# One 64-column product for queries and keys of the convolutional attention layer, spread by more PSUM copies

### What is the reference?

```python
w = jnp.einsum('oi,bihw->bohw', Wa, inputs)          # Wa is 192 x 256
query = w[:, :hc].reshape(bs, hc, height * width)     # hc = 32
key_ = w[:, hc:2 * hc].reshape(bs, hc, -1)
value = w[:, 2 * hc:].reshape(bs, c // 2, -1)
s = jnp.einsum('bcn,bcm->bnm', query, key_)
attn = jax.nn.softmax(s, axis=2)
y = jnp.einsum('bcm,bnm->bcn', value, attn)
o = jnp.einsum('oi,bihw->bohw', Wo, y.reshape(bs, c // 2, height, width)) * gamma[0] + inputs
```

### What was edited?

One product of 64 columns (32 query and 32 key columns that lie side by side in the weight array) replaces the two products of 96 columns, for each half of the positions. The three copies are no longer made by TensorE. ScalarE writes the high parts in three copies of 32 rows, from PSUM. VectorE writes the second high block of Q from the first, in SBUF, and both low blocks. Keys now have the low part in block 0 in both halves; before it was in block 1 for the first half. The durations that the scheduler assumes are changed, and every group of maxima waits for both pieces.

```diff
-    "direct": [("pe", 1.64), ("act", 0.8)], "direct_lo": [("dve", 0.83)], ...
+    "direct": [("pe", 1.64), ("act", 1.9)], "direct_lo": [("dve", 1.9)], ...
...
-PIECE_ORDER_1 = [(0, 0), (1, 0), (1, 1), (0, 1)]
...
-        for s, i in PIECE_ORDER_1:
-            step(("direct", s, i), queue="projections")
-            step(("direct_lo", s, i), ("direct", s, i))
-            ready[s, i] = ("direct_lo", s, i)
+        for i in range(NQ):
+            step(("direct", i), queue="projections")
+            step(("direct_lo", i), ("direct", i))
+            ready[0, i] = ready[1, i] = ("direct_lo", i)
...
-                for s, i in [(1, 0), (1, 1)] + [(0, i) for i in halves]:
-                    pe.wait_ge(*taken(("direct", s, i)))
+                for i in range(NQ):
+                    pe.wait_ge(*taken(("direct", i)))
...
-                    act.activation((Q, K)[s][0:SPLIT, 0, chunk(i)], bank(e)[0:SPLIT, :], ACT.Identity).then_inc(direct_hi, 1)
+                    for s, r in ((0, 0), (1, 1), (1, 2)):
+                        ins = act.activation((Q, K)[s][head_rows(r), 0, chunk(i)], bank(e)[head_rows(s), :], ACT.Identity)
+                    ins.then_inc(direct_hi, 1)
...
-                    dst = (Q, K)[s][r, 0, chunk(i)]
-                    dve.tensor_tensor(dst, bank(piece)[r, :], dst.bitcast(F32), ALU.subtract).then_inc(taken(piece)[0], 1)
+                    dve.tensor_scalar(Q[head_rows(1), 0, chunk(i)], Q[head_rows(0), 0, chunk(i)].bitcast(F32), 1.0, None, ALU.mult)
+                    for s, low in ((0, 2), (1, 0)):
+                        ins = dve.tensor_tensor((Q, K)[s][head_rows(low), 0, chunk(i)], bank(piece)[head_rows(s), :],
+                                                (Q, K)[s][head_rows(s), 0, chunk(i)].bitcast(F32), ALU.subtract)
+                    ins.then_inc(taken(piece)[0], 1)
...
-                    o = (Q1COL, K1COL)[s]
-                    of_both(bank(e)[0:SPLIT, :], lambda t: wa1_sb[:, t, o:o + SPLIT],
+                    of_both(bank(e)[0:2 * HC1, :], lambda t: wa1_sb[:, t, K1COL - HC1:K1COL + HC1],
                             lambda t: image[:, t, chunk(i)]).then_inc(filled(e)[0], 1)
```

More of the change, by code:

```diff
@@ L148 @@
 HOLDS = {
-    "direct": [("pe", 1.64), ("act", 0.8)], "direct_lo": [("dve", 0.83)], "qk": [("pe", 1.64)], "hi": [("act", 0.8)],
+    "direct": [("pe", 1.64), ("act", 1.9)], "direct_lo": [("dve", 1.9)], "qk": [("pe", 1.64)], "hi": [("act", 0.8)],
     "lo": [("dve", 0.83)], "stack": [("dma", 3.3)], "v": [("pe", 1.64), ("act", 0.8)], "max": [("pe", 0.41), ("dve", 1.37)],
@@ L658, in _ @@
                 elif what == "direct":
-                    _, s, i = e
+                    i = e[1]
                     act.wait_ge(*filled(e))
-                    act.activation((Q, K)[s][0:SPLIT, 0, chunk(i)], bank(e)[0:SPLIT, :], ACT.Identity).then_inc(direct_hi, 1)
+                    for s, r in ((0, 0), (1, 1), (1, 2)):
+                        ins = act.activation((Q, K)[s][head_rows(r), 0, chunk(i)], bank(e)[head_rows(s), :], ACT.Identity)
+                    ins.then_inc(direct_hi, 1)
                 elif what == "hi":
@@ L798, in _ @@
                 elif what == "direct_lo":
-                    _, s, i = e
-                    piece, r = ("direct", s, i), low_block(s, i)
+                    i = e[1]
+                    piece = ("direct", i)
                     dve.wait_ge(direct_hi, DIRECTS[piece])
-                    dst = (Q, K)[s][r, 0, chunk(i)]
-                    dve.tensor_tensor(dst, bank(piece)[r, :], dst.bitcast(F32), ALU.subtract).then_inc(taken(piece)[0], 1)
+                    dve.tensor_scalar(Q[head_rows(1), 0, chunk(i)], Q[head_rows(0), 0, chunk(i)].bitcast(F32), 1.0, None, ALU.mult)
[3 more added lines that the diff above has]
+                    ins.then_inc(taken(piece)[0], 1)
                 elif what == "lo":
```

### What does the profiler show before the change?

The page is one execution under the profiler, slowest core; times in us unless marked ns, Lnnn a source line. Parts: engine busy times, 40 slices in busy tenths (PEclk is TensorE's granted clock), DMA queues, the critical chain, the costliest instruction groups (busy, mean ns, idle before and its releaser), DMA issues.

```text
span 424.4 us, 6159 instructions; the slowest of 8 cores (421.4 to 424.4 us)
## 1 busy us (share of the span) xinstructions
PE 395.1 (93%) x2409; PEld 220.8 (52%) x2409; DVE 291.4 (69%) x340; ACT 208.1 (49%) x368; POOL 170.1 (40%) x83
## 2 busy tenths in 40 slices
PE   0989998996999999999999998999999999999997
PEld 0565566763467554554434454457655555433454
DVE  3102356675469878988797777348888888798874
ACT  0510735411325752977675640423853777767660
POOL 1200001421001955499491561000857299492760
PEclk9997999999999999999999999999999999999999
DMA  7800000000896000000000000699000000000002
GB/s 195 264 0 2 0 2 1 2 0 2 204 236 155 0 2 2 1 2 0 2 0 2 0 2 0 149 233 215 1 2 2 0 2 0 0 2 1 2 26 74
DMA packets 10989, 18.88 MB, mean 44 GB/s; under 512 B 1233, under 2 KB 3281, under 8 KB 10962
## 3 DMA queue, kind: packets, MB, share of 16 engines
q1 hardware_dynamic: 10962, 18.51, 18.0%
HBM read 4.87 MB, written 1.05 MB: 14 GB/s over the span
## 4 chain that ended last, share of the span: by engine, by line
PE 74%; DVE 14%; POOL 4%; ACT 3%; issue 3%; DMA 2%; SPq 0%; DVEq 0%; ACTq 0%; POOLq 0%
PE psum L868 17%; PE psum L1015 16%; PE psum L1044 14%; PE psum L1061 10%; DVE acc_dve L542 9%; PE psum L1075 5%; POOL acc_pool L542 3%; PE psum L1058 3%; PE psum L1026 2%; DMA cols_sb<-in_cols 2%; PE psum L1010 2%; PE psum L912 1%; DVE stats L739 1%; ACT prob L707 1%; PE psum L879 1%
## 5 line engine op out<-in xcount | busy, mean ns | idle before, releaser
L823 DVE TENSOR_REDUCE negmax<-psum 128x1 f32<-128x1024 f32 x136 | 161.3, 1219 | 34.8 <-PE psum L1015 34.6
L707 ACT ACTIVATE prob<-psum 128x512 f32<-128x512 f32 x272 | 146.4, 601 | 67.5 <-PE psum L1044 56.5
L542 POOL TENSOR_TENSOR acc_pool<-prob 128x1024 f32<-128x1024 f32 (+2 forms) x16 | 40.8, 2551 | 192.3 <-ACT prob L707 129.7
L1044 PE MATMUL psum<-Q,K 100*128 100x256 f32 (+1 forms) x416 | 104.3, 345 | 6.0 <-ACT prob L707 4.0
L542 POOL TENSOR_TENSOR acc_pool<-acc_pool,prob 128x1024 f32<-128x1024 f32 (+2 forms) x34 | 103.8, 3054 | 4.9
L1044 PEld LDWEIGHTS psum<-Q,K 100*128 100x128 f32 x416 | 65.7, 188 | 64.0 <-issue 45.4
L1015 PE MATMUL psum<-K,Q 96*128 96x512 f32 x272 | 92.7, 425 | 0.0
L1061 PE MATMUL psum<-prob,vT 128*32 128x256 f32 (+1 forms) x768 | 74.8, 461 | 0.0
L1015 PEld LDWEIGHTS psum<-K,Q 96*128 96x128 f32 x272 | 45.1, 189 | 21.7 <-issue 10.9
L542 DVE TENSOR_TENSOR acc_dve<-acc_dve,prob 128x256 f32<-128x256 f32 (+2 forms) x28 | 42.2, 1508 | 3.4 <-DVE acc_dve L542 0.5
L1061 PEld LDWEIGHTS psum<-prob,vT 128*32 128x32 f32 x768 | 16.8, 108 | 23.7 <-issue 14.6
(11 more groups left out here) (122 smaller groups left out, 295.3 us busy)
## 6 DMA issues: line engine op xcount, KB each, us to landing
K<-hi SPq DMA_DIRECT2D x12, 256.0 KB, 5.1
Q<-wqk_sb SPq DMA_DIRECT2D x12, 256.0 KB, 8.8
K<-lo SPq DMA_DIRECT2D x6, 256.0 KB, 5.6
Q<-products SPq DMA_DIRECT2D x6, 256.0 KB, 8.3
K<-products SPq DMA_DIRECT2D x6, 256.0 KB, 10.8
image<-in_x SPq DMA_DIRECT2D x4, 256.0 KB, 5.7
Q<-hi SPq DMA_DIRECT2D x4, 256.0 KB, 9.4
wqkv_sb<-in_wqkv2T SPq DMA_DIRECT2D x1, 768.0 KB, 8.9
```

The costliest lines, as they stand in the source:

```text
L542: engine.tensor_tensor(total, so_far, this, ALU.add).then_inc(summed[by], 1)
L707: act.activation(slot_of(layer, g, s)[:, at:at + width], bank(e)[:, 0:width], ACT.Exp, scale=1.0 if layer == 1 else SCALE).then_inc(taken( ...
L823: dve.tensor_reduce(negmax[group_number(e) % len(negmax)][:, at:at + 1], psum[:, two:two + 2, :].rearrange("p a n -> p (a n)"), AX_X, ALU. ...
L1044: ins = pe.matmul(bank(e)[:, a * w:(a + 1) * w], K[0:ROWS, h, kt * P:(kt + 1) * P], Q[0:ROWS, h, q0:q0 + w], start=True, stop=True)
```

### What were the times without the change?

| before | |
|---|---|
| median of 3 runs | 427.22 us (426.86 to 427.7) |
| profiled execution | 426.15 us, span 424.4 us on its slowest core |
| PE busy (TensorE matmul) | 395.1 us, 93% |
| DVE busy (VectorE) | 291.4 us, 69% |
| ACT busy (ScalarE) | 208.1 us, 49% |
| POOL busy (GpSimd) | 170.1 us, 40% |
| chain that ended last | PE 74%, DVE 14%, POOL 4%, ACT 3% |

### What was expected?

The prediction took TensorE to carry most of the kernel's chain of waits, with VectorE setting the pace at layer 1's first maxima. Sum: 427.2 - 1.0 + 0.3 = 426.5 us, range 424.8 to 428.3.

### What happened to the run time?

The kernel now needs 0.87% more time.

The changed kernel took 430.45 us (median of 5 runs, 429.81 to 432.4), the kernel before 426.97 us (5 runs). The ratio is 1.0087, 95% interval 1.0061 to 1.0112: 3.5 us slower. The profiled execution took 430.45 us against 426.15 us, its slowest core spans 428.7 us against 424.4 us. Executions in which the cores of one die ran at a lower clock than the others and took some per cent longer are left out of every time given here, and so are two cores of one trace from the moment their clock fell that way.

What follows compares the result with a forecast made beforehand.

Steps and rivals of the forecast that it cites:

- Two products of 64 columns: Before layer 1's first maximum, on TensorE: replacing four 96-column products (6.97 us) saves 3.5 us, if 64 columns take as long.
- For each product ScalarE makes three copies of 0.59 us: Ahead of layer 1's maxima: VectorE adds one copy and two subtractions of about 0.69 us; first maximum at 59.1, not 58.03 us.
- Both value products come ahead of the maxima: Layer 1: two value products of 1.95 us each keep TensorE working until 58.4 us, then it waits about 0.7 us.
- The work after the row of maxima is the same: Rest of the kernel after layer 1's row of maxima: TensorE is full, so about 1.0 us of gain should carry through.
- The shift of the PSUM banks: Layer 2: the row of maxima takes the last value product's bank and waits for its eviction; 0.3 us taken back.
- The strongest way to the other side: Scheduler's layer 1 order makes TensorE or VectorE wait longer; with bank shift in two layers 428.3 us; slower given 0.23.

### Why was the prediction wrong?

I forecast 426.5 us within 424.8 to 428.3; it became 430.45 us. The main cause of the measured outcome is TensorE's clock. The change takes 3.3 us of work from TensorE ahead of the first scores of the single-head layer (layer 1). The engine then stands idle for 3.4 us of the 13.0 us from its first product to its first score, against 0.7 us of 13.5 us before, while ScalarE and VectorE spread and reduce the rows. Its granted clock falls to half for 3.4 or 6.8 us on all eight cores. With filler products in the gaps, and the order of the work unchanged, the idle time was 0.3 us, the clock stayed full on all eight cores, and the layer ended 48.4 us after its first product instead of 49.6 to 51.0 us.

That is not the whole of it. The slowest core's span grew by 4.30 us: 2.10 us in layer 1, 1.21 us in the normalization behind it, where the clock was at half again, and 1.24 us in the transfers of layer 2, among which a 16 KB instruction fetch fell. The kernel with the fillers took 426.61 us, 0.9995 of the time before, but there all three losses were gone or rarer, so that time is not the worth of layer 1's clock alone.

- Two products of 64 columns save 3.5 us if they take as long as those of 96. Right: 3.65 us for the two against 6.97 us for the four.
- For each product ScalarE makes three copies of 0.59 us and VectorE takes three steps of about 0.69 us. Nearly right: 0.59 us each, and on VectorE 0.42 us for the copy within SBUF and 0.68 us for each subtraction. So the first maximum came 7.58 us after the first product; I had 8.0.
- Both value products come ahead of the maxima, so TensorE waits about 0.7 us. Wrong. The plan put one ahead, and TensorE waited 1.95 us; the gain up to the row of maxima was 0.46 us, not 0.95. With both value products put first, the row of maxima came 1.6 us earlier than before, and still the kernel took 431.4 us, as the clock fell on seven cores there too.
- The work after the row of maxima is the same and TensorE is full there, so the gain should carry through. This is the step that failed. The work was the same, but part of it ran at half clock: layer 1 ended 0.7 to 1.0 us later than before on six cores and 2.1 us later on two, instead of 1.0 us earlier. With the clock kept full by fillers it ended 0.5 us earlier on all eight. I had counted the idle time only as time lost once.
- The shift of the PSUM banks costs 0.3 us in layer 2. Right in kind: 0.17 us, the wait of the row of maxima for the last value copy.
- Missing from the sum were two terms at the start of layer 2. The clock was at half ahead of the projections on seven cores instead of two (1.2 us each). And a 16 KB instruction fetch lay among the stack transfers on six cores instead of one (1.2 to 1.5 us each). With sixteen one-column products early in layer 0 the fetch was ahead of the transfers on all eight cores and the delay was gone on all eight, though that kernel took 432.84 us, as its slowest core lost more to half clock in layer 0. With eight such products, as many as the change took away, the fetch stayed on six cores; so that the shorter instruction stream moved it in is likely but not shown.
- The strongest way to the other side was named as longer waits in layer 1 with the bank shift, 428.3 us. Waits there were, but a wait of 1.7 us set alone into the kernel before cost 1.8 us in layer 1 and left the clock full there. How long TensorE is idle in sum does not order the kernels between the ends. Up to the first score it was idle for 2.4 us with that wait and no core fell, for 1.7 us with the changed kernel's first gap filled and five cores fell, and for 2.0 us with both value products first and seven fell. Shown are the ends: 3.4 us with all eight cores at half, 0.3 us with none.

Open: which pattern of idle time brings the clock down in layer 1, and what sets on how many cores it is at half ahead of layer 2. The latter was two of eight before and with fillers in all gaps, and seven or eight in the changed kernel and with the wait alone. Open also is why one core of a kernel dips, or has the fetch among its transfers, and its neighbour doesn't; no run was made for these.

### What carries over to other kernels?

Work taken from TensorE ahead of a place where it must wait for other engines is not a gain by itself: look at the granted clock of each core after the place, stretch by stretch, and not only at the chain of waits. If the idle time can't be filled with work that is due anyway, measure it with filler products; here 16 of them brought the kernel back to the time before the change and not below it. Where the order of the work is a static plan, print the plan before the forecast instead of guessing it: one value product stood elsewhere than I expected, and the wait was 1.95 us and not 0.7 us. Where a transfer is on the path, look on which cores an instruction fetch lies among its packets before a difference of a microsecond is given to the change itself.

### What did the runs show of the hardware?

- On cores that run the same instructions in the same order, one layer ended at 47.32, 48.55 or 51.05 us after its first product, depending on the granted clock: full throughout, at 0.50 for a short dip, or at 0.50 for about 10 us.
- TensorE's clock stayed at 1.00 over a stretch of 4 us with 2.32 us of work when the next 4 us held 4.00 us of it, and fell to 0.50 after two stretches with 2.05 and 2.53 us. No single wait before that fall was longer than 1.95 us. The sum of idle time does not tell: up to the first score 2.4 us went with a fall on no core, 1.7 us with a fall on five.
- One 16 KB instruction fetch among transfers of 256 KB delayed what waited for them by 0.6 to 1.8 us (15.28 to 15.47 us against 16.11 to 17.06 us, 62 cores).
- Ahead of layer 1 the cores of one program also differ by their clock: in the kernel with sixteen small products the first query and key product came at 47.37 us on a core without a dip and at 53.45 us on one whose clock was at 0.50 from 27.8 to 41.4 us.
